# Group-norm attention over 16 images: g's second slab's first operand made ahead of the first slab's T4, and the last output tile made last on a seeded bank

### What is the reference?

```python
h = group_norm(x, gn_w, gn_b)                  # x: (16, 512, 32, 32) f32, 32 groups
q, k, v = split(einsum('bchw,oc->bohw', h, qkv_w) + qkv_b)
attn = softmax(einsum('bnc,bmc->bnm', q, k) / sqrt(512))   # N = 1024 positions
h = einsum('bnm,bmc->bnc', attn, v)
return x + einsum('bchw,oc->bohw', h, proj_w) + proj_b
```

### What was edited?

In `GH_ORDER` and in the programs of ScalarE and VectorE the operand (1, P1) and the operand (0, P4), which is made from T4, change places, and on ScalarE the copy `g_b11_out(1)` stands ahead of both. In the first batch alone the first seed of the scores, `s_seed_u(0, 0)`, moves ahead of the casts (0, P5) and (1, P6).

In the last batch the second half's output tiles 0 to 2 are accumulated in three rounds (two, two and four of the eight blocks of positions) and tile 3 is made whole after them, in bank 0, which VectorE has filled with (x + offset) times the sums; the multiplication by the inverse then gives tile 3 with no addition. ScalarE adds the offsets of tiles 3 and 0 to x ahead; GpSimd adds x to tile 0. The load of the inverse over the sums waits for that filling, and the tiles are stored in the order 1, 0, 2, 3.

```diff
1951.02 0.50 PE L432 MATMUL ps<-pt_hi,v_hi 128*128 128x512 f32 x1 [0.30 <-DVE pt_lo L1162]
...
1953.82 4.38 DVE L1162 TENSOR_TENSOR pt_lo<-st,pt_hi 128x1024 fp32r<-128x1024 f32 x2
...
 -69,7 +69,7 1951.02 0.50 PE L432 MATMUL ps<-pt_hi,v_hi 128*128 128x512 f32 x1 [0.30 <-DVE pt_lo L1162]
...
1953.82 4.38 DVE L1162 TENSOR_TENSOR pt_lo<-st,pt_hi 128x1024 fp32r<-128x1024 f32 x2
...

     GN = len(G_ORDER)
     G_AT = {sp: i + 1 for i, sp in enumerate(G_ORDER)}
 
-    GH_ORDER = [(0, P1), (0, P7), (0, P6), (0, P2), (0, P4), (1, P1), (0, P3), (1, P7),
+    GH_ORDER = [(0, P1), (0, P7), (0, P6), (0, P2), (1, P1), (0, P4), (0, P3), (1, P7),
                 (1, P2), (0, P5), (1, P6), (1, P4), (1, P3), (1, P5)]
     GH_AT = {sp: i + 1 for i, sp in enumerate(GH_ORDER)}
 
1951.02 0.50 PE L432 MATMUL ps<-pt_hi,v_hi 128*128 128x512 f32 x1 [0.30 <-DVE pt_lo L1162]
...
1953.82 4.38 DVE L1162 TENSOR_TENSOR pt_lo<-st,pt_hi 128x1024 fp32r<-128x1024 f32 x2
...
 -204,7 +204,7 1951.02 0.50 PE L432 MATMUL ps<-pt_hi,v_hi 128*128 128x512 f32 x1 [0.30 <-DVE pt_lo L1162]
...
1953.82 4.38 DVE L1162 TENSOR_TENSOR pt_lo<-st,pt_hi 128x1024 fp32r<-128x1024 f32 x2
...

         res0_in, res1_in, fin = sem("res0_in"), sem("res1_in"), sem("fin")
         scaled, done = sem("scaled"), sem("done")
         stored = [sem(f"stored{k}") for k in range(2)]
-        last_in = sem("last_in")
+        last_in, last_off, last_seed, last_sum = (sem(n) for n in ("last_in", "last_off", "last_seed", "last_sum"))
         pool_at = sem("pool_at")
 
 
1951.02 0.50 PE L432 MATMUL ps<-pt_hi,v_hi 128*128 128x512 f32 x1 [0.30 <-DVE pt_lo L1162]
...
1953.82 4.38 DVE L1162 TENSOR_TENSOR pt_lo<-st,pt_hi 128x1024 fp32r<-128x1024 f32 x2
...
 -750,18 +750,25 1951.02 0.50 PE L432 MATMUL ps<-pt_hi,v_hi 128*128 128x512 f32 x1 [0.30 <-DVE pt_lo L1162]
...
1953.82 4.38 DVE L1162 TENSOR_TENSOR pt_lo<-st,pt_hi 128x1024 fp32r<-128x1024 f32 x2
...

                     mm.then_inc(o_mm, 1)
 
             def outputs_by_tile():
-                for half in range(2):
-                    for j in range(CT):
-                        js = slice(j * P, (j + 1) * P)
-                        if half == 0:
+
+                def some(bank, j, ms, seeded=False):
+                    js = slice(j * P, (j + 1) * P)
+                    for m in ms:
+                        if j == 0:
+                            pe.wait_ge(p_lod, at(b, 2 * Q, Q + m // 2 + 1))
+                        mm = product(bank, (v_hi[:, m, js], v_lo[:, m, js]), (pt_hi[:, m, :], pt_lo[:, m, 1, :]),
+                                     m == 0 and not seeded, m == NT - 1, seeded=seeded)
+                    return mm
+
+                for q in range(NT // 4):
+                    for j in range(CT - 1):
+                        if q == 0:
                             bank_left(1, j)
-                        for m in range(half * NT // 2, (half + 1) * NT // 2):
-                            if j == 0:
-                                pe.wait_ge(p_lod, at(b, 2 * Q, Q + m // 2 + 1))
-                            mm = product(4 + j, (v_hi[:, m, js], v_lo[:, m, js]),
-                                         (pt_hi[:, m, :], pt_lo[:, m, 1, :]), m == 0, m == NT - 1)
-                        if half == 1:
-                            mm.then_inc(o_mm, NT // CT)
+                        some(CT + j, j, range(2 * q, 2 * q + 2))
+                for j in range(CT - 1):
+                    some(CT + j, j, range(NT // 2, NT)).then_inc(o_mm, 1)
+                pe.wait_ge(last_seed, 1)
+                some(0, CT - 1, range(NT), seeded=True).then_inc(o_mm, 1)
 
             for s, p in G_ORDER:
                 g_product(s, p)
1951.02 0.50 PE L432 MATMUL ps<-pt_hi,v_hi 128*128 128x512 f32 x1 [0.30 <-DVE pt_lo L1162]
...
1953.82 4.38 DVE L1162 TENSOR_TENSOR pt_lo<-st,pt_hi 128x1024 fp32r<-128x1024 f32 x2
...
 -932,15 +939,18 1951.02 0.50 PE L432 MATMUL ps<-pt_hi,v_hi 128*128 128x512 f32 x1 [0.30 <-DVE pt_lo L1162]
...
1953.82 4.38 DVE L1162 TENSOR_TENSOR pt_lo<-st,pt_hi 128x1024 fp32r<-128x1024 f32 x2
...

             g_hi_half(0, P6)
             g_seed_y(1)
             g_hi_half(0, P2)
-            g_hi_half(0, P4)
             g_b11_out(1)
             g_hi_half(1, P1)
+            g_hi_half(0, P4)
             g_hi_half(0, P3)
             g_hi_half(1, P7)
             g_hi_half(1, P2)
+            if before is None:
+                s_seed_u(0, 0)
             g_hi_half(0, P5)
             g_hi_half(1, P6)
-            s_seed_u(0, 0)
+            if before is not None:
+                s_seed_u(0, 0)
             g_hi_half(1, P4)
             g_hi_half(1, P3)
             if before is None:
1951.02 0.50 PE L432 MATMUL ps<-pt_hi,v_hi 128*128 128x512 f32 x1 [0.30 <-DVE pt_lo L1162]
...
1953.82 4.38 DVE L1162 TENSOR_TENSOR pt_lo<-st,pt_hi 128x1024 fp32r<-128x1024 f32 x2
...
 -1028,6 +1038,11 1951.02 0.50 PE L432 MATMUL ps<-pt_hi,v_hi 128*128 128x512 f32 x1 [0.30 <-DVE pt_lo L1162]
...
1953.82 4.38 DVE L1162 TENSOR_TENSOR pt_lo<-st,pt_hi 128x1024 fp32r<-128x1024 f32 x2
...

             if nxt is not None:
                 for p in H_ORDERS[1][1:]:
                     h_hi_half(act, nxt, p)
+            else:
+                act.wait_ge(last_in, 32)
+                for j in (CT - 1, 0):
+                    nc.scalar.activation(ob_tile(1, j), ob_tile(1, j), ACT.Identity,
+                                         bias=obias[:, j:j + 1]).then_inc(last_off, 1)
 
 
         def dve_batch(dve, b, nxt, before):
1951.02 0.50 PE L432 MATMUL ps<-pt_hi,v_hi 128*128 128x512 f32 x1 [0.30 <-DVE pt_lo L1162]
...
1953.82 4.38 DVE L1162 TENSOR_TENSOR pt_lo<-st,pt_hi 128x1024 fp32r<-128x1024 f32 x2
...
 -1184,17 +1199,33 1951.02 0.50 PE L432 MATMUL ps<-pt_hi,v_hi 128*128 128x512 f32 x1 [0.30 <-DVE pt_lo L1162]
...
1953.82 4.38 DVE L1162 TENSOR_TENSOR pt_lo<-st,pt_hi 128x1024 fp32r<-128x1024 f32 x2
...

             def last_tile(ch, j, k):
                 nc.vector.tensor_tensor(ps[:, 4 * ch + j, :], ps[:, 4 * ch + j, :], tot[:, ch, :],
                                         ALU.mult).then_inc(scaled, 1)
-                dve.wait_ge(scaled, k + 1)
+                dve.wait_ge(scaled, k)
                 to = res[:, j, :] if ch == 0 else ob_tile(1, j)
                 nc.vector.scalar_tensor_tensor(out=to, in0=ps[:, 4 * ch + j, :], scalar=obias[:, j:j + 1],
                                                in1=to, op0=ALU.add, op1=ALU.add).then_inc(done, 1)
 
-            def last_outputs(ch):
+            def last_outputs():
+                last = CT - 1
                 dve.wait_ge(last_in, 32)
-                dve.wait_ge(inverse, at(b, 32, 16 * (ch + 1)))
-                for j in range(CT):
-                    dve.wait_ge(o_mm, at(b, 2 * NT, NT if ch == 0 else NT + 2 * (j + 1)))
-                    last_tile(ch, j, ch * CT + j)
+                dve.wait_ge(inverse, at(b, 32, 16))
+                dve.wait_ge(o_mm, at(b, 2 * NT, NT))
+                last_tile(0, 0, 1)
+                inverted(1)
+
+                dve.wait_ge(last_off, 1)
+                dve.wait_ge(done, 1)
+                nc.vector.tensor_tensor(ps[:, 0, :], ob_tile(1, last), tot[:, 1, :], ALU.mult).then_inc(last_seed, 1)
+                for j in range(1, CT):
+                    last_tile(0, j, j + 1)
+                dve.wait_ge(inverse, at(b, 32, 32))
+                dve.wait_ge(stored[0], at(b, 16, 0))
+                dve.wait_ge(o_mm, at(b, 2 * NT, NT + 1))
+                nc.vector.tensor_tensor(ob[:, 0, :], ps[:, CT, :], tot[:, 1, :], ALU.mult).then_inc(scaled, 1)
+                for j in range(1, last):
+                    dve.wait_ge(o_mm, at(b, 2 * NT, NT + j + 1))
+                    last_tile(1, j, CT + j + 1)
+                dve.wait_ge(o_mm, at(b, 2 * NT, NT + CT))
+                nc.vector.tensor_tensor(ob_tile(1, last), ps[:, 0, :], tot[:, 1, :], ALU.mult).then_inc(done, 1)
 
             if before is not None:
                 for j in O_ORDER:
1951.02 0.50 PE L432 MATMUL ps<-pt_hi,v_hi 128*128 128x512 f32 x1 [0.30 <-DVE pt_lo L1162]
...
1953.82 4.38 DVE L1162 TENSOR_TENSOR pt_lo<-st,pt_hi 128x1024 fp32r<-128x1024 f32 x2
...
 -1213,8 +1244,8 1951.02 0.50 PE L432 MATMUL ps<-pt_hi,v_hi 128*128 128x512 f32 x1 [0.30 <-DVE pt_lo L1162]
...
1953.82 4.38 DVE L1162 TENSOR_TENSOR pt_lo<-st,pt_hi 128x1024 fp32r<-128x1024 f32 x2
...

             g_lo_half(0, P6)
             g_lo_half(0, P2)
             g_t4(0)
+            g_lo_half(1, P1)
             g_lo_half(0, P4)
-            g_lo_half(1, P1)
             g_lo_half(0, P3)
             g_lo_half(1, P7)
             g_t1(0)
1951.02 0.50 PE L432 MATMUL ps<-pt_hi,v_hi 128*128 128x512 f32 x1 [0.30 <-DVE pt_lo L1162]
...
1953.82 4.38 DVE L1162 TENSOR_TENSOR pt_lo<-st,pt_hi 128x1024 fp32r<-128x1024 f32 x2
...
 -1330,12 +1361,11 1951.02 0.50 PE L432 MATMUL ps<-pt_hi,v_hi 128*128 128x512 f32 x1 [0.30 <-DVE pt_lo L1162]
...
1953.82 4.38 DVE L1162 TENSOR_TENSOR pt_lo<-st,pt_hi 128x1024 fp32r<-128x1024 f32 x2
...

```

(30 more changed lines are left out.)

### What does the profiler show before the change?

How to read it: one execution, slowest core, us unless ns; L and a number is a source line. 1 busy time by engine, 2 the same in 40 slices (tenths; PEclk the granted TensorE clock), 3 DMA queues, 4 the chain that set the end, 5 groups by cost and what they waited for, 6 DMA issues and landing times.

```text
span 1975.8 us, 29006 instructions
## 1 busy us (share of the span) xinstructions
PE 1963.4 (99%) x9904; PEld 1676.0 (85%) x9904; DVE 1645.7 (83%) x2368; ACT 1002.9 (51%) x1525; POOL 280.5 (14%) x308
## 2 busy tenths in 40 slices
PE   8999999999999999999999999999999999999999
PEld 6788888888888888888888888888888888888887
DVE  8797887978879798796988979788797887979868
ACT  6564454554545455454644546445454454545542
POOL 2030110201102020120201103011020110202001
PEclk9999999999999999999999999999999999999999
DMA  5324415243152522425234252441524315252232
GB/s 203 134 86 144 160 33 202 80 172 131 43 191 85 202 96 89 144 91 196 96 117 144 79 192 90 143 158 33 202 80 167 135 39 195 85 202 96 83 110 75
DMA packets 72699, 246.93 MB, mean 125 GB/s; under 512 B 13536, under 2 KB 13536, under 8 KB 64480
## 3 DMA queue, kind: packets, MB, share of 16 engines
q1 hardware_dynamic: 72544, 246.57, 35.0%
q0 software_dynamic: 128, 0.01, 0.0%
HBM read 205.53 MB, written 40.96 MB: 125 GB/s over the span
## 4 chain that ended last, share of the span: by engine, by line
PE 95%; DVE 3%; DMA 0%; ACT 0%; issue 0%; SPq 0%; DVEq 0%; ACTq 0%
PE ps L432 32%; PE ps L433 32%; PE ps L434 32%; DMA xs_b<-in_x 0%; DVE st L1144 0%; DVE h_lo L379 0%; DVE acc L1155 0%; DVE v_lo L1181 0%; DVE wm_lo L580 0%; DVE g_lo L1066 0%; DVE pt_lo L1162 0%; SPq L465 0%; ACT g_hi L822 0%; DVE bn L276 0%; DVE ws_lo L518 0%
## 5 line engine op out<-in xcount | busy, mean ns | idle before, releaser
L432 PE MATMUL ps<-pt_hi,v_hi 128*128 128x512 f32 x1024 | 398.7, 389 | 0.3 <-DVE pt_lo L1162 0.3
L433 PE MATMUL ps<-pt_lo,v_hi 128*128 128x512 f32 x1024 | 398.6, 389 | 0.0
L434 PE MATMUL ps<-pt_hi,v_lo 128*128 128x512 f32 x1024 | 398.3, 389 | 0.0
L432 PE MATMUL ps<-g_hi,h_hi 128*128 128x512 f32 x896 | 348.9, 389 | 1.3 <-DVE g_lo L1066 0.6
L434 PE MATMUL ps<-g_hi,h_lo 128*128 128x512 f32 x896 | 348.6, 389 | 0.0
L433 PE MATMUL ps<-g_lo,h_hi 128*128 128x512 f32 x896 | 348.6, 389 | 0.0
L434 PE MATMUL ps<-pv_hi,h_lo 128*128 128x256 f32 x896 | 253.6, 283 | 0.0
L433 PE MATMUL ps<-pv_lo,h_hi 128*128 128x256 f32 x896 | 253.6, 283 | 0.0
L432 PE MATMUL ps<-pv_hi,h_hi 128*128 128x256 f32 x896 | 253.5, 283 | 0.0
L1348 POOL PARTITION_ALL_REDUCE tot<-acc x32 | 70.4, 2199 | 1129.8 <-DVE acc L1138 1129.8
L432 PEld LDWEIGHTS ps<-pt_hi,v_hi 128*128 128x128 f32 x1024 | 192.3, 188 | 40.2 <-DVE pt_lo L1162 0.7
(11 more groups left out here) (153 smaller groups left out, 3401.7 us busy)
## 6 DMA issues: line engine op xcount, KB each, us to landing
res<-in_x SPq DMA_DIRECT2D x31, 1024.0 KB, 5.2
wm_hi<-wm_keep SPq DMA_DIRECT2D x15, 1792.0 KB, 7.2
wm_lo<-wm_keep SPq DMA_DIRECT2D x15, 1792.0 KB, 11.1
pv_hi<-pv_keep SPq DMA_DIRECT2D x15, 1792.0 KB, 7.2
pv_lo<-pv_keep SPq DMA_DIRECT2D x15, 1792.0 KB, 11.1
xs_b<-in_x SPq DMA_DIRECT2D x17, 1024.0 KB, 5.0
xs_a<-in_x SPq DMA_DIRECT2D x16, 1024.0 KB, 4.7
ob<-in_x SPq DMA_DIRECT2D x15, 1024.0 KB, 7.0
```

The lines of the kernel that those rows point to most:

```text
L432: nc.tensor.matmul(ps[:, bank, cs], lh, rh, start=first, stop=False, skip_group_check=seeded)
L433: nc.tensor.matmul(ps[:, bank, cs], lh, rl, start=False, stop=False, skip_group_check=seeded)
L434: return nc.tensor.matmul(ps[:, bank, cs], ll, rh, start=False, stop=last, skip_group_check=seeded)
```

### How fast was the old version?

| what | before |
|---|---|
| time, median of 3 (lowest to highest) | 1978.5 us (1977.52 to 1978.75) |
| profiled execution: its own time, its span | 1977.62 us, 1975.8 us |
| TensorE matmuls busy | 1963.4 us, 99% |
| VectorE, ScalarE, GpSimd busy | 1645.7, 1002.9, 280.5 us |
| granted TensorE clock | 1.00 |
| waits of TensorE, whole span | 8.1 us in 6 waits, 7.8 of them in the first 60 us |
| one product of the g and score stages | 6 matmuls, one every 0.23 us |
| end of the last matmul, of the last VectorE operation, of the span | 1971.8, 1973.3, 1975.8 us |

### Faster or slower?

In the diff above, the two timeline rows at the head of each hunk (1951.02 and 1953.82 us) are rows of the kernel before; they are no part of the edit.

A forecast was written before the change was run, and what follows sets the result against it. TensorE, busy 1963.4 of 1975.8 us, was taken to bound the kernel. Gains of 1.2 + 0.46 + 0.75 = 2.4 us, and a little more behind each wait, gave 1975.8 us, range 1974.2 to 1977.8 us.

The forecast's parts named there:

- Nothing from the middle batches: Fourteen middle batches: the new order of g's operands meets no TensorE wait it could remove; gain nothing.
- The first batch: Start of the first batch's scores: three TensorE waits cost 1.7 us in all; 1.2 us of it goes.
- the first wait: First batch's scores, 0.65 us listed, 0.81 with its extra cost: goes, as ScalarE makes the operand ending it earlier.
- the two others: First batch's scores, 0.30 and 0.25 us listed, 0.46 and 0.41 with extra cost: about half goes.
- the seed's share: First batch: the seed behind the third wait moves two casts forward; part of the 1.2 us, no size of its own.
- The wait for the second pair's lower half: Last batch's outputs: wait of 0.30 us, 0.46 by starts, goes, as three output tiles use the first pair before.
- a little more: Matmul behind each wait takes 0.47 to 0.50 us instead of 0.39; extra gain beyond the 2.4 us sum.
- The addition behind the last matmul: End of the kernel: only the 0.70 us multiplication stands before the store, the 0.75 us addition goes.
- The margin of the new rounds: Last batch: later lower halves end at 1958.2 us, the last first needed near 1958.8; thin but enough.
- The way to a slower kernel: Middle batches: later T4 operand delays the scores' first seed, 0.46 us in 14 batches, 6.4 us; chance of slower 0.03.

### Why was the prediction right, and where a step of it missed?

The prediction was 1975.8 us, from 1974.2 to 1977.8, and most likely no difference of over 0.2%; the kernel takes 1975.07 us where it took 1977.82, a ratio of 0.9986 (0.998 to 0.9992). The forecast gain was 2.7 us from a median of 1978.5 us of three runs, the measured one 2.75 us from that of 22.

**Main cause.** The time fell at three places, none of them in the fourteen middle batches: by 1.11 us of TensorE's waits at the start of the first batch's scores, by 0.64 us at one wait in the last batch's outputs, and by 0.79 us of VectorE's work behind the last matmul. These three, read from the profiled executions, add up to 2.54 us. With the new order of the operands alone the kernel took 1976.51 us and with the new end of the last batch alone 1976.13, both against 1977.66: 1.15 and 1.53 us. Neither difference is clear of the noise by itself; the distances within the traces are.

**Nothing from the middle batches.** Forecast, as the kernel before showed all waits of TensorE but one in its first 60 us. So it was. VectorE's second T4 comes earlier there too (in one of them 7.54 us behind the first T4 before, 6.69 after), but TensorE is busy for 1400.00 us from 300 to 1700 us with either order: the operand was always there before it was needed.

**The first batch: the total came close, its make-up did not.** The forecast was 1.2 us out of 1.7 us of waits: the first wait gone for the operand made earlier, and about half of the two others, partly since the first seed moves forward. 1.11 us were gained, and the first wait did go. But the seed's share is nil: with the first seed alone put back in its old place the stretch from the first g stage to the last batch's outputs took 1891.81 us where it took 1891.78, only 0.03 more. The wait for that seed came back and a fourth wait, ahead of the second slab's P2, which the forecast didn't count because it was too short to be listed, shrank from 0.87 to 0.29 us. The change itself had let this fourth wait grow from 0.30 to 0.87 us. By starts the four waits together fell from 1.99 to 1.16 us, only 0.83; most of the other 0.28 us lie in the matmuls behind each wait (the next start came 0.30 to 0.34 us later instead of 0.23), which the forecast had left out of its 1.2. That 1.2 came so near to 1.11 is in part luck.

All these waits stand on one chain: VectorE's sums and lower halves from the first T4 to the second, then ScalarE's instructions up to the second slab's seed. What the change took out of that chain are two idle times of VectorE, 0.70 and 0.37 us as listed, spent waiting for ScalarE's casts: the second slab's T4 started 6.43 us behind the first slab's where it was 7.55, and from there to the matmul behind the fourth wait it is 4.05 us before and after. What TensorE's waits cost in all shrinks by that, wherever they fall. With one 0.52 us cast for a later stage moved behind the second slab's seed, in one run, the same stretch took 1891.28 us, another 0.50 less. The Trainium skill, on its page "Perfetto Trace Analysis" under "Optimization Strategy", advises to find the gaps on the most contended engine, see what blocks them and make those dependencies start sooner. The trace agrees, with the addition that starting sooner what ended a gap (the seed, 0.03 us) did not pay: the idle time to remove stood some steps up the chain.

**The wait for the second pair's lower half.** In the last batch the outputs waited for VectorE's lower half of the second pair of tiles of exponentials; three tiles now use the first pair before any needs the second. Forecast 0.46 us, measured 0.64. The step between two starts was 0.69 us instead of 0.23, but the matmul behind it started 0.35 us later rather than 0.23, and the next seven steps took 0.233 us each. The forecast named this cost and left it at "a little more". With the outputs accumulated in three rounds over all four tiles, and nothing else changed, the stretch to the last matmul shrank by the full 0.64 us (23.64 where it was 24.28).

**The addition behind the last matmul.** The last tile needs no addition of x and offset, as its bank was filled with them ahead. Forecast 0.75 us, the addition's own duration; measured 0.79. VectorE's two operations lasted 1.48 us together, the one that is left lasts 0.69. What the new order of stores and the sum moved to GpSimd add to this wasn't separated, but from VectorE's end to the end of the span it is 2.52 us in both kernels.

**The margin of the new rounds.** The forecast held the time between the last lower half and its first use thin but enough, 0.6 us; it is 0.51 us (1956.84 to 1957.35), and no wait appeared. That lower half is late while GpSimd works: it takes 3.26 us instead of 1.23 (1953.58 to 1956.84) while GpSimd sums from 1952.66 to 1956.75, and it ends 0.09 us behind that sum. The Trainium skill, on "SBUF — State Buffer" under "Who interferes with whom", says that a VectorE instruction with two SBUF inputs contends with a GpSimd instruction that reads SBUF. The trace agrees, by the 3.26 us. By these rows it was not held up for the whole of the sum: the 0.09 us behind the sum are too short for the 1.23 us that it takes elsewhere.

**The way to a slower kernel.** A wait for the T4 operand, now one place later, in each middle batch would have given 1982.5 us. None appeared; from the first batch's scores to the last batch's outputs it is 1883.51 us with the old order and with the new.

### What carries over to other kernels?

Before reordering work in a loop, look at which of its iterations the bottleneck engine waits in at all: here a change to all sixteen batches paid in one, and two edits of the last batch paid for the rest. Waits that lie on one chain are to be added up and traced back to an idle time further up. Here an earlier start of what ended one of the waits (a seed, 0.03 us) only shifted the waiting, while 1.12 us taken out of VectorE's part of the chain gave 1.11, and 0.52 taken out of ScalarE's part gave 0.50, as long as a wait was left to shrink. Behind the last matmul an operation has nothing to hide behind: the addition of 0.75 us, folded into the accumulation beforehand, gave 0.79 us.

### What did the runs show that was not expected?

The setup and the first g stage's products, for TensorE the same in all seven kernels, ended anywhere from 53.92 to 54.79 us (the start of the first g stage's last matmul), a spread of 0.87 us that is as large as the single parts of this gain. Distances between marks in one trace repeated to within 0.05 us, and told apart what the times of single runs could not.

A row that merges two instructions can hide their difference: the two lower halves that the timeline of the kernel before lists with 4.38 us together took 1.19 and 3.27 us, not 2.2 each. The first started 0.20 us ahead of GpSimd's sum (1953.82 and 1954.02), the second within it.
